# Splitting the experts' weights on GpSimd during the attention, and a reordered start of the FFN

## The chip, the cores and the metric

The kernel runs as one launch on the 8 cores of one Trainium2 chip. Nothing passes between the cores: each handles one half of one of four sequences. Cores 0 to 3 are on one die, 4 to 7 on the other. The metric is device time in microseconds of the slowest core. In the profile the engines are PE (TensorE), DVE (VectorE), ACT (ScalarE), POOL (GpSimd) and SP (SyncE, which only issues DMAs here).

## The reference, cut to what matters

One transformer layer with two post-norms, on x of 4 x 2048 x 256:

```python
x = layernorm(x + attention(x))        # 16 heads of 16, 32-token blocks; part of the block pairs exact, the rest by block means
logits = x @ router_w + router_bias    # 16 columns: 15 experts and the identity
probs = softmax(logits); top_w, top_i = top_k(probs, 2)
combine = one_hot(top_i) weighted by top_w / (sum(top_w) + 1e-6)
routed = combine[:, 15] * x
for e in range(15):                    # every expert on every token, weighted by combine
    routed += combine[:, e] * ((silu(x @ gate_w[e]) * (x @ up_w[e])) @ down_w[e])
shared = (silu(causal_conv3(x)) * (x @ shared_up)) @ shared_down
x = layernorm(x + shared + routed)
```

## The kernel before

Each core owns 1024 tokens (OWN_T) of a sequence and computes the keys and values of all 2048. Three functions follow one another, each a block in which every engine has its own instruction list and engines wait for each other by semaphores; between two blocks all engines meet.

`prepare` computes Q, K, V, the block means and the choice of block pairs. Its many working tiles (`search`, `low`, `work`, `ge`, `tie_rank`, `full_q` among them) are allocated separately.

`attend` goes through 16 heads of 32 steps. A step has one 128x512 tile of scores for the row maxima (PE, then `pair_max` on DVE at L917, one per two steps), and one tile of transposed scores for an earlier place (PE, exp on ACT at L895, product with V on PE). The exp side runs LAG = 44 steps behind. Once per head, when the maxima of head h are known (`mfull`, L921), POOL's list runs `rounding(h)` (three ops on 128x8), `shift(h)` (L840 and L845, two subtractions of 128x512), `low_max(h + 2)` and, at the top of the next head, `expand`. SP then stores the result of L840 with `store_shift` (L759), and goes on to load the next head's operands, masks, and at the end of its turn the gate and up weights of one expert (L804, L805) and in the last eight heads a tile of x (L808). In the last head DVE and PE also handle the two "halo" tokens ahead of the core's own, which the convolution needs.

`ffn` handles two chunks (`ch`) of 512 tokens. A chunk has 16 items: 15 experts and the shared convolution. To keep float32 accuracy, every product is three float16 products, hi x hi, hi x lo and lo x hi, so the weights and the activations must be split: hi = float16(64 w), lo = 64 w - hi. PE's list for item e is `up` (12 products of 512 columns, 24 for the last item; L1656, for the first item L1665 to L1670) and then `down` of item e - 2 (12 products of 256 columns; L1693 to L1695). `up` of item e waits for the product `h` (DVE, L1529) of item e - 2; `down` of an item waits for `h_lo` (POOL, L1310), and for `add_y` (DVE, L1537) of the item two before it, which empties its PSUM half. ACT gives silu (L1373) and `h_hi` (L1361).

The weights are split in the FFN itself: ACT writes hi and then 64 w over w (`split_gu` L1345 and L1346, `split_down` L1353 and L1354), POOL subtracts (L1292, L1297). Three experts' gate and up weights are split ahead of the first product, the rest are spread over the items of the first chunk. The down weights come by one DMA of 1920 KB at the start of the FFN (L1273).

The start of a chunk is `front_a` (x + att on DVE at L1430, then the variance), `root` (ACT, a Sqrt at L1318), `front_b` (normalise, L1412), the transposes (PE, L1604 in the first chunk) and their copies and splits, `front_c` (logits and their maximum) and `front_d` (softmax and choice of the two experts, L1496 to L1519, some 20 small DVE instructions). For the first chunk these stand ahead of the items, with the routing inside item 0; for the second they are spread over items 3 to 12 of the first chunk. In chunk 0 the code of DVE's items reads:

```python
h(ch, e, p)
if ch == 0 and e == 0:
    dve.wait_ge(route_ready, 1)
    front_c(0, routed)
    front_d(0, 0, 0)
if ch == 0 and e == 1:
    halo_columns()
if e == 0:
    ...   # ysum = x1 * comb[identity] + x1, L1562
if ch or e >= 2:
    add_y(*divmod(ch * ITEMS + e - 2, ITEMS))
```

ACT uses Exp, Sqrt and Silu, which need different tables; a table load (ACT_TABLE_LOAD) is put in automatically ahead of the first instruction that needs another one.

## Time and profile before

| | |
|---|---|
| time before, three runs | 613.65, 615.62, 634.64 us, median 615.62 |
| the profiled execution | 612.11 us, its slowest core's span 610.3 us |
| spans of the eight cores | 606.5 to 610.3 us |
| busy, of the span | PE 544.2 us (89%), DVE 493.9 (81%), ACT 400.6 (66%), POOL 165.1 (27%) |
| prepare | 0 to some 90 us |
| attention | some 90 to 446 us, heads at about 19.8 us each |
| FFN | 446 to 610 us: first chunk's items to 531, second's to 596, then the last sums and the store |

The profile is of one execution, of its slowest core. Times are us from the span's start. A timeline row reads: start, duration, engine, line, operation, output <- inputs with shapes, count of merged instructions, and in brackets the idle time of the engine before it and the instruction that ended that. PE's busy time is modelled: its instructions overlap. A row of stages reads: from:to, length, us busy (and instructions) of PE, PE's weight loads, DVE, ACT and POOL, the clock granted to PE as a share of the full one, the mean busy share of the DMA engines, GB/s.

### The profile page before, as it was taken

What the parts mean: (1) busy time and instruction counts of PE and PEld (TensorE: products, weight loads), DVE (VectorE), ACT (ScalarE), POOL (GpSimd) and SP (SyncE); (2) the same over time, 40 slices, a digit from 0 to 9 for tenths busy, and PEclk for the clock granted to TensorE, in tenths of its full rate; (3) what the DMA queues carried; (4) which work ended last, traced back from release to release, by engine and by line L of the source; (5) the groups of instructions that cost most, each with busy time, mean ns of one, the idle gap of its engine ahead of it and who ended that gap; (6) DMA issues with size and microseconds to landing.
All of it is one profiled execution on the core that took longest, in us unless ns stands there. A gap on an engine that the chain in (4) does not pass through costs nothing. (4 is left out here: it accounts for less than half of the span.)

```text
span 610.3 us, 12206 instructions; the slowest of 8 cores (606.5 to 610.3 us)
## 1 busy us (share of the span) xinstructions
PE 544.2 (89%) x4579; PEld 215.1 (35%) x4579; DVE 493.9 (81%) x836; ACT 400.6 (66%) x779; POOL 165.1 (27%) x224
## 2 busy tenths in 40 slices
PE   1967668999999999999999999999947999899993
PEld 0513431122323323232223222323224566466652
DVE  2588879989999999999899989992158787886555
ACT  1533110289899999999899989998756788242222
POOL 8242430210222012211221021102024677333221
PEclk9998995589999999999999999999969899999998
DMA  8332920037447753766457655741040000001000
GB/s 228 121 105 81 131 45 31 18 49 111 78 71 112 119 84 71 97 118 96 81 92 125 93 93 85 115 75 35 1 174 2 2 1 1 0 2 35 0 1 34
DMA packets 33280, 42.87 MB, mean 70 GB/s; under 512 B 8067, under 2 KB 23685, under 8 KB 33094
## 3 DMA queue, kind: packets, MB, share of 16 engines
q1 hardware_dynamic: 32582, 41.46, 36.6%
q10 hardware_dynamic: 640, 0.64, 0.5%
q8 instruction: 36, 0.59, 0.5%
q14 instruction: 22, 0.18, 0.1%
HBM read 33.02 MB, written 6.56 MB: 65 GB/s over the span
## 5 line engine op out<-in xcount | busy, mean ns | idle before, releaser
L917 DVE TENSOR_REDUCE mx<-s 128x1 f32<-128x1024 f32 x256 | 298.9, 1219 | 11.0 <-PE s L1040 8.7
L895 ACT ACTIVATE pt<-s 128x512 f32<-128x512 f32 x512 | 272.7, 600 | 35.8 <-PE s L1056 33.4
L1040 PE MATMUL s<-ka,qa 64*128 64x512 f16 x512 | 169.3, 407 | 5.5 <-DVE mx L917 2.7
L1080 PE MATMUL acc<-pt,v 128*32 128x256 f32 x2048 | 164.3, 393 | 0.8
L1056 PE MATMUL s<-qa,ka 64*128 64x512 f16 x512 | 160.6, 386 | 3.3 <-issue 2.9
L1080 PEld LDWEIGHTS acc<-pt,v 128*32 128x32 f32 x2048 | 40.9, 108 | 98.9 <-ACT pt L895 59.5
L1056 PEld LDWEIGHTS s<-qa,ka 64*128 64x128 f16 x512 | 36.4, 93 | 108.3 <-ACT pt L895 79.3
L827 POOL TENSOR_TENSOR mb<-mfull,down 128x8 f16<-128x8 f32 x16 | 3.5, 221 | 235.2 <-DVE mfull L921 235.2
L1373 ACT ACTIVATE sg<-gu 128x512 f32<-128x512 f32 x32 | 19.1, 596 | 60.3 <-PE gu L1656 59.0
L1310 POOL TENSOR_TENSOR h_lo<-hh,h_hi 128x512 f16<-128x512 f32 x32 | 37.1, 1161 | 72.4 <-ACT h_hi L1361 72.4
L1529 DVE TENSOR_TENSOR hh<-sg,gu 128x512 f32<-128x512 f32 x32 | 22.0, 686 | 36.7 <-issue 32.1
L1537 DVE SCALAR_TENSOR_TENSOR ysum<-yd,comb,ysum 128x256 f32<-128x256 f32 x120 | 49.7, 477 | 1.4 <-PE yd L1695 1.4
L1656 PE MATMUL gu<-x_hi,gu_hi 128*128 128x512 f16 x116 | 44.4, 383 | 2.5 <-DVE hh L1529 2.5
L1040 PEld LDWEIGHTS s<-ka,qa 64*128 64x128 f16 x512 | 35.3, 94 | 27.0 <-DVE mx L917 21.7
L1656 PE MATMUL gu<-x_lo,gu_hi 128*128 128x512 f16 x116 | 44.4, 383 | 0.0
L1656 PE MATMUL gu<-x_hi,gu_lo 128*128 128x512 f16 x116 | 44.3, 382 | 0.0
L1693 PE MATMUL yd<-down_hi,h_hi 128*128 128x256 f16 x120 | 33.0, 275 | 3.3 <-POOL h_lo L1310 3.3
L1694 PE MATMUL yd<-down_lo,h_hi 128*128 128x256 f16 x120 | 32.9, 274 | 0.0
L1695 PE MATMUL yd<-down_hi,h_lo 128*128 128x256 f16 x120 | 32.9, 274 | 0.0
L472 PE MATMUL ps_qk<-gu_w,wk 128*128 128x512 f32 x32 | 17.9, 671 | 12.9 <-DMA bias_qk<-in_bias_qk 12.9
L840 POOL TENSOR_TENSOR em<-em,sh 128x512 f16<-128x512 f16 x16 | 18.6, 1160 | 29.6 <-ACT sh L869 29.6
L383 DVE TENSOR_SCALAR_CACHE_REDUCE maskb<-norm,st 128x512 f16<-128x512 f32 x33 | 24.6, 746 | 1.2
(269 smaller groups left out, 603.8 us busy)
## 6 DMA issues: line engine op xcount, KB each, us to landing
qa<-s_q SPq DMA_DIRECT2D x96, 128.0 KB, 4.4
ka<-s_k SPq DMA_DIRECT2D x96, 64.0 KB, 4.6
qa<-em SPq DMA_DIRECT2D x134, 16.0 KB, 1.8
s_k<-parts SPq DMA_DIRECT2D x8, 256.0 KB, 2.1
s_wide<-em SPq DMA_DIRECT2D x15, 128.0 KB, 5.1
qa<-s_wide SPq DMA_DIRECT2D x30, 64.0 KB, 4.2
gu_w<-in_gate SPq DMA_DIRECT2D x15, 128.0 KB, 4.0
gu_w<-in_up SPq DMA_DIRECT2D x15, 128.0 KB, 4.6
```

The source lines that it names most:

```text
L383: nc.vector.tensor_scalar(maskb[:], norm[:], v, 0.0, ALU.is_ge, ALU.add, accum_out=CNT).then_inc(counted, 1)
L895: nc.scalar.activation(pt[:, tile % PTS], s2[:, entry % RINGS], ACT.Exp, scale=1.0 / SCORE_UNIT).then_inc(s2_free, 1)
L917: nc.vector.reduce_max(mx[:, h % TINY, tq, half:half + 1], s1[:, entry % 2].rearrange("p a k -> p (a k)"), AX_X).then_inc(s1_free, 1)
L1040: mm = nc.tensor.matmul(s1[:, entry % 2, w % 2], qa[0:ROWS, h % 2, kc, tq * P:(tq + 1) * P], ka[0:ROWS, h % 2, kc * CHUNK:(kc + 1) * CHUNK ...
L1056: nc.tensor.matmul(s2[:, entry % RINGS], ka[ROWS:P, h % 2, k * P:(k + 1) * P], qa[ROWS:P, h % 2, k // 4, c * CHUNK:(c + 1) * CHUNK], start ...
L1080: last = nc.tensor.matmul(acc[i * VW:(i + 1) * VW, h % 2], v[:, h, k], probs, start=(k == 0), stop=(k == KT - 1))
L1310: nc.gpsimd.tensor_tensor(h_lo[:, n % HRING], hh[:, n % ITEMS % 2], h_hi[:, n % HRING], ALU.subtract).then_inc(h_lo_ready, 1)
L1537: last = nc.vector.scalar_tensor_tensor(ysum[:, s, j], yd[:, e % 2, j], weight, ysum[:, s, j], ALU.mult, ALU.add)
L1656: last = nc.tensor.matmul(dst, w, x[:, s, a, c0:c0 + CHUNK], start=(i == 0), stop=(i == len(passes) - 1))
L1693: nc.tensor.matmul(yd[:, e % 2, j], h_hi[:, n % HRING, cols], hi, start=True, stop=False)
L1694: nc.tensor.matmul(yd[:, e % 2, j], h_hi[:, n % HRING, cols], lo, start=False, stop=False)
L1695: last = nc.tensor.matmul(yd[:, e % 2, j], h_lo[:, n % HRING, cols], hi, start=False, stop=True)
```

## The change

`gu_w` and `down_w` become tiles that live through attention and FFN. While the attention runs, SP also loads the down weights, one expert per head, behind its gate and up weights, and POOL splits one expert per head behind that head's `shift` and `low_max`: three instructions for gate and up (128x512) and three for down (128x256), each waiting for the one before. The halves hi and lo take the place of the float32 weight in the same bytes, so the FFN's separate tiles `gu_hi`, `gu_lo`, `down_hi`, `down_lo` go. The working tiles of `prepare` named above move onto the bytes of `down_w`; SP waits for the last store from them before the first weights.

In the FFN, ACT and POOL split only the shared item's weights (at items 4 and 6). `x + att` for heads 0 to 14 of both chunks is summed on DVE in the attention's last head (`residual`), in place in `xin`; `front_a` adds head 15 alone. `front_b` signals each of the four tiles, and the first transposes go tile by tile. ACT runs a throwaway Sqrt at the attention's end and throwaway Sqrt, Exp and Silu instructions ahead of and behind the places that need another table (`preload`). The routing of chunk 0 moves from item 0 behind `h` of item 1, and is cut in two by a `yield`, with `h` of item 2 between; the start of `ysum` moves to item 2, and `add_y` of item 0 from item 2 to item 3.

```diff
-        search = sb("search", [P, S_ALL])
+        early, taken = keep["early"], [0]
...
+        search = over_weights(S_ALL)
...
+        RESIDUAL_AT = ALL + 31
...
                     if h >= 1:
-                        sp.dma_start(gu_w[:, h - 1, 0], t["gate"][:, h - 1]).then_inc(w_in, 16)
-                        sp.dma_start(gu_w[:, h - 1, 1], t["up"][:, h - 1]).then_inc(w_in, 16)
+                        if h == 1:
+                            sp.wait_ge(out_stored, 16 * 3)
+                        for dst, src in ((gu_w[:, h - 1, 0], t["gate"]), (gu_w[:, h - 1, 1], t["up"]), (down_w[:, h - 1], t["down"])):
+                            sp.dma_start(dst, src[:, h - 1]).then_inc(w_in[(h - 1) % 2], 16)
...
+                def split(i, w, scaled):
+
+                    halves = w.bitcast(F16)
+                    hi, lo = halves[..., 0:D], halves[..., D:2 * D]
+                    nc.gpsimd.tensor_scalar(scaled, w, W_UNIT, None, ALU.mult).then_inc(split_done, 1)
+                    pool.wait_ge(split_done, 3 * i + 1)
+                    nc.gpsimd.tensor_copy(hi, scaled).then_inc(split_done, 1)
+                    pool.wait_ge(split_done, 3 * i + 2)
+                    nc.gpsimd.tensor_tensor(lo, scaled, hi, ALU.subtract).then_inc(split_done, 1)
+                    pool.wait_ge(split_done, 3 * i + 3)
+
+                def split_expert(e):
+
+                    pool.wait_ge(w_in[e % 2], 16 * 3 * (e // 2 + 1))
+                    split(2 * e, gu_w[:, e], scaled[:])
+                    split(2 * e + 1, down_w[:, e], scaled[:, 0])
...
                     shift(h)
                     if h + 2 < HEADS:
                         low_max(h + 2)
+                    if h >= 2:
+                        split_expert(h - 2)
+                split_expert(EXPERTS - 1)
+                pool.wait_ge(split_done, 3 * 2 * EXPERTS)
...
                 evacuate(HEADS - 1)
+                nc.scalar.activation(neg[:], identity[:, 0:1], ACT.Sqrt)
                 act.wait_ge(os_ready, HEADS)
...
+                def residual():
+
+                    dve.wait_ge(x_in, 16 * (OWN_T // P))
+                    dve.wait_ge(s1_free, S1["fold", HEADS - 2] + 1)
+                    for c in range(QCH):
+                        x = xin[:, c].rearrange("p j (h d) -> p j h d", h=HEADS)[:, :, 0:HEADS - 1]
+                        a = att[:, 0:HEADS - 1, c * 4:(c + 1) * 4].rearrange("p h j d -> p j h d")
+                        nc.vector.tensor_tensor(x, x, a, ALU.add).then_inc(residual_done, 1)
...
-                sp.dma_start(down_w[:], t["down"]).then_inc(down_in, 16)
...
-                for i in range(GU_AHEAD):
-                    split_gu(i)
-                for i in range(DOWN_AHEAD):
-                    split_down(i)
...
+                def preload(function):
+
+                    nc.scalar.activation(next(spare), eps[:], function)
+
                 def root(var, ready, done, count, s):
+                    preload(ACT.Sqrt)
                     act.wait_ge(ready, count)
                     nc.scalar.activation(std[:, s], var, ACT.Sqrt, bias=eps[:, 0:1]).then_inc(done, 1)
+                    if count > 1 or s:
+                        preload(ACT.Silu)
...
                 def front_exp(ch):
+                    preload(ACT.Exp)
                     act.wait_ge(logit_ready, ch + 1)
                     nc.scalar.activation(prob[:], prob[:], ACT.Exp).then_inc(exp_done, 1)
+                    preload(ACT.Silu)
...
                             front_exp(0)
-                            for i in range(DOWN_AHEAD):
-                                split_down(i)
                         if ch or e:
                             h_first(ch * ITEMS + e - 1)
...
-                        if ch == 0 and e + GU_AHEAD < ITEMS:
-                            split_gu(e + GU_AHEAD)
-                        if ch == 0 and e + DOWN_AHEAD < ITEMS:
-                            split_down(e + DOWN_AHEAD)
+                        if ch == 0 and e == SHARED_GU_AT:
+                            split_shared(0)
+                        if ch == 0 and e == SHARED_DOWN_AT:
+                            split_shared(1)
...
-                    nc.vector.tensor_tensor(x1[:, s].rearrange("p j (h d) -> p j h d", h=HEADS),
-                                            xin[:, s].rearrange("p j (h d) -> p j h d", h=HEADS), a, ALU.add).then_inc(seq, 1)
+                    x = xin[:, s, :, (HEADS - 1) * HD:]
+                    nc.vector.tensor_tensor(x, x, att[:, HEADS - 1, ch * TJ:(ch + 1) * TJ], ALU.add).then_inc(seq, 1)
...
                     step(nc.vector.reduce_sum(col[:, 0], gt[:], AX_X))
+                    yield
                     for j in range(TJ):
...
                             front_c(0, routed)
-                            front_d(0, 0, 0)
                         if ch == 0 and e == 1:
                             halo_columns()
-                        if e == 0:
-                            dve.wait_ge(x1_ready, ch + 1)
+                            rest = front_d(0, 0, 0)
+                            next(rest)
+                        if ch == 0 and e == 2:
+                            next(rest, None)
+                        if e == (0 if ch else 2):
+                            dve.wait_ge(x1_ready, (ch + 1) * TJ)
...
-                        if ch or e >= 2:
+                        if ch == 0 and e == 3:
+                            add_y(0, 0)
+                        if ch or e >= 3:
                             add_y(*divmod(ch * ITEMS + e - 2, ITEMS))
...
                 def first_turn():
-                    pe.wait_ge(x1_ready, 1)
-                    for a in range(HALVES):
-                        for j in range(TJ):
+                    for j in range(TJ):
+                        pe.wait_ge(x1_ready, j + 1)
+                        for a in range(HALVES):
                             last = nc.tensor.transpose(gu[:, 1, a, j * P:(j + 1) * P], x1[:, 0, j, a * P:(a + 1) * P], identity[:])
```

## Rows read from the trace of the kernel before

**Rows 1.** Stages of the span

```profile
106.00:430.00 324.00, 318.43 (x3288) 95.32 (x3286) 299.84 (x315) 280.20 (x555) 55.10 (x107) 0.97 0.53 86
...
446.00:458.00 12.00, 4.89 (x18) 2.60 (x19) 7.56 (x21) 7.47 (x12) 3.48 (x4) 0.57 0.62 221
...
531.00:596.00 65.00, 65.00 (x399) 38.57 (x397) 41.96 (x98) 20.67 (x36) 18.50 (x16) 1.00 0.03 9
```

**Rows 2.** Timeline from the attention's end to the first products

```profile
446.42 1.22 DVE L1430 TENSOR_TENSOR x<-xin,att 128x1024 f32<-128x1024 f32 x1 [0.72 <-PEq L733]
...
449.58 1.28 ACT L1318 ACT_TABLE_LOAD   x1
...
451.42 1.38 DVE L1412 TENSOR_SCALAR x<-x,mv,rstd 128x256 f32<-128x256 f32 x4
...
452.86 1.97 PE L1604 MATMUL gu<-identity,x 128*128 128x128 f32 x8 [7.91 <-DVE x L1412]
...
454.86 0.69 DVE L1443 COPY xT<-gu 128x512 f32<-128x512 f32 x1 [2.06 <-PE gu L1604]
```

**Rows 3.** Timeline of PE in the FFN's first chunk

```profile
468.00 0.28 PE L1693 MATMUL yd<-down_hi,h_hi 128*128 128x256 f16 x1 [1.82 <-POOL h_lo L1310]
...
471.94 0.39 PE L1656 MATMUL gu<-x_hi,gu_hi 128*128 128x512 f16 x1 [2.45 <-DVE hh L1529]
...
477.53 0.38 PE L1656 MATMUL gu<-x_hi,gu_hi 128*128 128x512 f16 x1
...
481.43 0.38 PE L1656 MATMUL gu<-x_hi,gu_hi 128*128 128x512 f16 x1
...
488.42 0.28 PE L1693 MATMUL yd<-down_hi,h_hi 128*128 128x256 f16 x1 [0.33 <-POOL h_lo L1310]
...
525.53 0.39 PE L1656 MATMUL gu<-x_hi,sh_hi 128*128 128x512 f16 x1 [1.82 <-DVE hh L1529]
```

**Rows 4.** One microsecond as a stage, columns as in Rows 1

```profile
473.00:474.00 1.00, 1.00 (x4) 0.34 (x3) 1.00 (x4) 1.00 (x4) 1.00 (x2) 0.65 0.00 0
```

**Rows 5.** Timeline of DVE, routing of both chunks

```profile
461.44 0.22 DVE L1496 TENSOR_REDUCE col<-prob 128x4 f32<-128x64 f32 x1 [0.32 <-ACT prob L1365]
...
463.83 1.86 DVE L1509 TENSOR_TENSOR_SCAN rank<-eq 128x16 f32<-128x16 f32 x4
...
466.96 1.06 DVE L1517 TENSOR_TENSOR comb<-gt,col 128x64 f32<-128x64 f32 x1
...
469.14 2.01 DVE L1562 SCALAR_TENSOR_TENSOR ysum<-x,comb 128x256 f32<-128x256 f32 x4
...
518.10 1.82 DVE L1498 TENSOR_TENSOR prob<-prob,col 128x64 f32<-128x64 f32 x1
...
522.57 0.45 DVE L1509 TENSOR_TENSOR_SCAN rank<-eq 128x16 f32<-128x16 f32 x4
...
524.29 0.23 DVE L1517 TENSOR_TENSOR comb<-gt,col 128x64 f32<-128x64 f32 x1
```

**Rows 6.** Timeline of POOL in the first chunk

```profile
466.79 1.15 POOL L1310 TENSOR_TENSOR h_lo<-hh,h_hi 128x512 f16<-128x512 f32 x1 [1.24 <-ACT h_hi L1361]
```

**Rows 7.** Timeline of POOL in one head of the attention

```profile
195.69 1.05 POOL L845 TENSOR_TENSOR low_arg<-low_t,sh 128x512 f32<-128x512 f32 x1
...
211.55 0.20 POOL L827 TENSOR_TENSOR mb<-mfull,down 128x8 f16<-128x8 f32 x1 [14.01 <-DVE mfull L921]
```

**Rows 8.** POOL's groups by line (count, us busy, mean ns, idle before)

```profile
L1292 POOL TENSOR_TENSOR gu_lo<-gu_w,gu_hi 128x512 f16<-128x512 f32 x15 | 17.3, 1159 | 1.6 <-ACT gu_w L1346 1.6
```

**Rows 9.** Who SP waited for (us in total, times, longest us)

```profile
SPq L759 <- POOL em L840: 109.6, 16, 18.6
```

**Rows 10.** Timeline of DVE in the attention

```profile
194.35 9.20 DVE L917 TENSOR_REDUCE mx<-s 128x1 f32<-128x1024 f32 x8 [0.23 <-PE s L1040]
...
444.98 0.16 DVE L927 SCALAR_TENSOR_TENSOR den<-me,s 128x8 f32<-128x8 f32 x1 [9.35 <-PE s L1096]
```

**Rows 11.** The page's costliest groups

```profile
L917 DVE TENSOR_REDUCE mx<-s 128x1 f32<-128x1024 f32 x256 | 298.9, 1219 | 11.0 <-PE s L1040 8.7
```

More of the change, by code:

```diff
@@ L114, in prepare @@
         halo_bd = sb("halo_bd", [P, HALVES, HALO, HEADS])
-        low = sb("low", [P, SEGW])
+        low = over_weights(SEGW)
         norm = sb("norm", [P, SEGW])
-        work = sb("work", [P, SEGW])
-        ge = sb("ge", [P, SEGW])
-        tie_rank = sb("tie_rank", [P, SEGW])
+        work = over_weights(SEGW)
+        ge = over_weights(SEGW)
+        tie_rank = over_weights(SEGW)
         maskb = sb("maskb", [P, SEGW], F16)
@@ L598, in _, with attend @@
                 own_blocks(low_at_ps, low, small[:, C_SEL:C_SEL + P // 2]).then_inc(low_ready, 1)
-def attend(nc, t, scr, keep, att, gu_w, w_in, xin, x_in):
+def attend(nc, t, scr, keep, att, gu_w, down_w, w_in, xin, x_in):
     with ExitStack() as ctx:
@@ L1013, in _ @@
                         halo_variance()
+                    if step == RESIDUAL_AT:
+                        residual()
                 normalise(HEADS - 1)
@@ L1176, in _, with ffn @@
                 fold(HEADS - 1)
-def ffn(nc, t, att, xh, hmv, hflag, identity, out, gu_w, w_in, xin, x_in):
+def ffn(nc, t, att, xh, hmv, hflag, identity, out, gu_w, down_w, xin):
     with ExitStack() as ctx:
@@ L1207, in ffn @@
         hstd = sb("hstd", [HALO, 2])
-        eps = sb("eps", [P, 1])
+        eps, idle = sb("eps", [P, 1]), sb("idle", [P, 12])
+        spare = (idle[:, i:i + 1] for i in range(12))
         x1 = sb("x1", [P, 2, TJ, D])
@@ L1391, in chunk @@
                             front_exp(ch + 1)
-                for i in range(GU_AHEAD):
-                    split_gu(i)
                 front_ln(0, 0)
                 nc.scalar.activation(hstd[:, 0:1], hmv[:, 1:2], ACT.Sqrt, bias=eps[0:HALO, 0:1]).then_inc(halo_std, 1)
+                preload(ACT.Silu)
                 first_turn()
@@ L1413, in normalise @@
                                                        ALU.subtract, ALU.mult)
+                        if tile_ready is not None:
+                            last.then_inc(tile_ready, 1)
                     return last
@@ L1582, in chunk @@
                             if e == 12:
-                                front_d(ch + 1, 1 - s, base)
+                                for part in front_d(ch + 1, 1 - s, base):
+                                    pass
                 front_a(0, 0, 0)
@@ L1648, in up @@
                         pe.wait_ge(x_lo_ready, ch + 1)
-                    if ch == 0:
-                        pe.wait_ge(gu_lo_ready, e + 1)
+                    if ch == 0 and e == EXPERTS:
+                        pe.wait_ge(shared_lo_ready, 1)
                     def product(dst, terms):
@@ L1683, in down @@
                     pe.wait_ge(yd_free, n + 1)
-                    if ch == 0:
-                        pe.wait_ge(down_lo_ready, e + 1)
+                    if ch == 0 and e == EXPERTS:
+                        pe.wait_ge(shared_lo_ready, 2)
                     if n == 1:
@@ L1762, in build @@
         gu_w = sb("gu_w", [P, EXPERTS, 2, D])
+        down_w = sb("down_w", [INNER, EXPERTS, D])
         xin = sb("xin", [P, QCH, CHUNK // P, D])
-        w_in, x_in = (ctx.enter_context(nc.semaphore(n)) for n in ("ffn_w_in", "ffn_x_in"))
+        w_in = [ctx.enter_context(nc.semaphore(f"ffn_w_in{k}")) for k in range(2)]
+        x_in = ctx.enter_context(nc.semaphore("ffn_x_in"))
         with ExitStack() as inner:
@@ L1793, in build @@
             prepare(nc, t, scr, keep)
-            attend(nc, t, scr, keep, att, gu_w, w_in, xin, x_in)
-        ffn(nc, t, att, xh, hmv, hflag, identity, out, gu_w, w_in, xin, x_in)
+            attend(nc, t, scr, keep, att, gu_w, down_w, w_in, xin, x_in)
+        ffn(nc, t, att, xh, hmv, hflag, identity, out, gu_w, down_w, xin)
 def kernel(L0_attn_X, L0_attn_Wq, L0_attn_bq, L0_attn_Wk, L0_attn_bk, L0_attn_Wv, L0_attn_bv, L0_ffn_router_w,
```

80 lines of the change are left out of this document (35 added, 45 removed).

## The prediction

> **What bounds the kernel now.** I read the stages first, then the chain of waits from the end backwards, then each engine's timeline where the chain changed engine. The reader is to see in the stages [rows 1] that three parts have three different limits. In the attention PE is busy 318.4 of 324 us and DVE 299.8, POOL only 55.1. In the second chunk of the FFN PE is busy all of 65 us at the full clock (2.4 GHz): nothing there can be won without fewer products, and the change takes none away. Between them, from 446 to 458 us, PE works 4.9 of 12 us at a granted clock of 0.57. So the time that can be won lies between 446 and 531 us.
>
> The front is one chain [rows 2]: x + att (1.22 us on DVE), statistics, a table load on ACT that begins at 449.58 and takes 1.28, the normalisation at 451.42 (1.38), eight transposes at 452.86 (1.97), and only at 454.86 the first copy on DVE that leads to the low halves. ACT's three splits end where the load begins, just as the variance is there, so they and the variance are late together; taking one away alone would win nothing.
>
> In the first chunk I look for PE's idle time [rows 3]. Undisturbed items begin 3.90 us apart (477.53, 481.43). Against this PE loses 1.82 us ahead of 468.00, 2.45 ahead of 471.94, 0.33 ahead of 488.42 and 1.82 ahead of 525.53. And the item that begins at 471.94 takes 5.59 us to the next one, 1.69 too many: after those two gaps the clock is at half rate for a while, 0.65 on average in the microsecond at 473 [rows 4]. These five make 8.1 us. The two large gaps come from DVE: it does the routing of chunk 0 from 461.44 on and `ysum` (469.14, 2.01 us) before the product `h` of item 1, the 0.8 us that end at 471.94 [rows 3, 5]. The routing takes so long because some of its instructions stand still: `comb` takes 1.06 us at 466.96 and 0.23 at 524.29, `prob` 1.82 at 518.10, the four scans 1.86 at 463.83 and 0.45 at 522.57 [rows 5]. The long `comb` ends at 468.02, just behind POOL's h_lo (466.79 + 1.15 = 467.94) [rows 6]: an instruction with two SBUF inputs waits until POOL's instruction is over.
>
> **The change, part by part.** *Splits on POOL.* Six instructions per head. A subtraction of 128x512 takes 1.16 us [rows 8]. The multiplication and the copy have no row at this shape and type; from below I take them at half of that (one input), from above at the whole: 3.5 to 5.2 us per expert with the half-size three. I take 5.2, nearest to the two-input rows. They begin behind `low_arg` (195.69 + 1.05) and POOL then has 14.0 us with nothing to do before `rounding` of the next head [rows 7]. So they cost nothing, at up to 14 us per head; above that each us is paid once in each of 13 heads. Queued behind them are `expand` and through it SP's store of the masks; SP reaches that store some ten us after the shift, behind 8 stores and 14 loads, so 5.2 us are covered there too. The last expert's split begins after its load, behind the last shift at about 417 us, and the attention ends at 446.
>
> *The added load.* One 128 KB DMA per head at the end of SP's turn, some 0.45 us of issue. SP afterwards waits for POOL's shift, 109.6 us in 16 heads or 6.9 each [rows 9], and that covers the issue and the transfer. If the cover were gone, the stores that PE's scores need would come 0.5 us later, at most 7 us in all. The one 1920 KB load leaves the FFN's start; nothing there waited for it alone.
>
> *Residual.* Two additions of 960 elements, 1.22 x 960/1024 = 1.15 us each, on DVE in the last head, where DVE then waits 9.35 us for the last fold [rows 10]. Free. If that wait were gone, 2.3 us.
>
> *The front.* The addition of 64 elements per row is the size of `comb`: 0.23 us instead of 1.22 wins 1.0. The Sqrt table is there already: 1.28. ACT's splits are off the path. The normalisation so begins 2.3 us earlier, at 449.1. With tile-wise signals PE starts after 0.35 us rather than 1.38 and is bound by its own 1.97; the last transpose wins 1.05. Sum 3.35 us. Bounds: 2.4, if the half clock (0.57 in this stretch) lasts one us further into the first products, as PE starts earlier; 3.8, if the copies on ACT come in step with the transposes. ACT's extra table load at the attention's end takes 1.28 us beside DVE's last three instructions from 444.98; I count 0 for it, 0.15 at worst. The other preloads I count at 0 within 0.2: a load that is needed already begins as soon as ACT has finished the instruction before.
>
> *Chunk 0.* `h` of item 1 no longer waits for the routing: the gap ahead of 468.00 and the one ahead of 471.94 go in their present form, and with them the half clock, 1.82 + 2.45 + 1.69 = 5.96 us. What is late next is `down` of item 2: it needs `add_y(0)`, which now stands behind routing, `ysum` and `h` of item 3. I follow DVE from `h` of item 1, some 460.8 on the shifted clock: halo columns 0.4, first part of the routing 2.4 (461.44 to 463.83), `h` 0.7, second part 2.2 to 5.3 (from the scans to the end of `comb`'s scaling, chunk 1 and chunk 0), `ysum` 2.0 at most, `h` 0.7, `add_y` as four instructions of the size of `ysum`, 1.7. That is 470.9 to 474.0. PE, at 3.90 an item, comes to it at 470.5. A gap of 0.4 to 3.5 us remains; POOL has one instruction of 1.15 us per item left instead of three, so I take 1.4, nearer to the undisturbed end. The 0.33 us ahead of 488.42 go (ACT has no splits ahead of the second Sqrt, and the variance comes earlier). Of the 1.82 ahead of 525.53 I keep 0.1: `prob` alone wins 1.6 when POOL no longer splits. The shared item's two splits stand at items 4 and 6, where PE runs two items ahead. Won in chunk 0: 8.1 - 1.4 - 0.1 = 6.6 us.
>
> *Sum.* 3.35 + 6.6 = 10.0 us; nothing in the attention, nothing in the second chunk or the end. The profiled execution took 612.11 us (span 610.3 and 1.8 around it), so the same execution would take 602.1. The median of the three runs shown is 3.5 us above the profiled one, the lowest 1.5 above; with 2.4 for that the forecast is 604.5 us.
>
> **A rule against this change.** The long `comb` [rows 5, 6] shows what POOL's work can cost DVE, and the change puts some 78 us of such work beside an engine that is 93% busy. The Trainium skill (GPSIMD Engine Reference, section Key points) says that GpSimd shares its SBUF interfaces with VectorE and that they collide for VectorE instructions in a two-port mode or with two SBUF inputs. By that rule the trace agrees for `comb`, and the row maxima, with one input in PSUM, are outside it.
>
> **The rivals.** (1) *Slower: the splits hold up the row maxima.* Mechanism: a DVE instruction of the attention waits for the end of POOL's instruction, as `comb` does. Place: the maxima at the beginning of each head. DVE has 24.2 us free in 16 heads, 1.5 per head. It decides from 1.5 + 10.0/15 = 2.2 us of waiting per head; if DVE stood still for all 5.2 us, 15 x 3.7 = 55 us are paid and the time is 604.5 + 55 = 660. For it: `comb`, `prob`. Against it: eight maxima follow one another in 9.20 us, 1.15 each, while POOL does the shift and `low_arg` in the same stretch [rows 7, 10], no longer than the mean of 1.219 over all [rows 11]. Chance 0.04; a partial form (the four small instructions per head that read SBUF, up to 1.16 each) 0.05, at 608 to 630.
> (2) *The routing stays the bound.* `add_y(0)` is late by the full 3.5 us, the clock falls again as at 473 and takes 1.7: 10.0 - 2.1 - 1.7 = 6.2 won, 608.3 us. For it: the order of DVE's list. Against it: POOL is nearly idle there. Chance 0.18.
> (3) *No gap remains.* 3.8 + 8.1 = 11.9 won and up to 0.5 from small waits, 602 us. For it: the chunk after it shows PE without a gap [rows 1]. Chance 0.16.
> (4) *The change doesn't do what it says:* the multiplication on POOL takes several times the rows, the splits reach the FFN, and PE waits for weights there. Six instructions would have to take over 14 us. 612 to 618 us, chance 0.03.
>
> **How the numbers follow.** The forecast has 0.54, with its own range of 602 to 607. With the bounds of the front (1 us down, 0.45 up), the gap (2.1 down, 1.4 up), the added load (part of its 7 us) and 1.5 us between executions, the range is 600 to 611. A change of under 2% is about what a measurement of this kernel can't tell from none; 2% of 615.62 is 12.3 us, to 603.3. The forecast is at 1.8%, so faster by over 2% takes most of rival 3 and a part of the forecast's spread, 0.24; slower by over 2% (above 628) takes rival 1 and a little more, 0.05; within 2% has 0.71.
>
> **What would show it.** Right: attention of the same length, heads at 19.8 us with POOL idle at each `rounding`; the normalisation 2.3 us earlier after the FFN's start (446.42 to 451.42 before), with no table load right ahead of it; first chunk with PE gaps of about 1.5 us in all, the one at `down` of item 2 ended by `add_y`; no half clock after the first products; the second chunk unchanged. Wrong: longer maxima or scores waiting for shift stores in the attention; `comb` and the scans again above a us; POOL's multiplication far above 1.16 us.

## The result and the profile after

The changed kernel takes 606.6 us (median of four runs, 604.6 to 607.5). Its ratio to the kernel before is 0.9865, with a 95% interval of 0.9815 to 0.9914; in a second set of runs it took 607.2 us and the ratio was 0.9907 (0.9875 to 0.9939). So it is faster by about 1%, within the 2% that the forecast called "within 2%", and 2 us above the forecast of 604.5. In some executions, mostly of the kernel before and of the one with its order alone changed, the cores of one die or of both ran at a lower granted clock throughout; they are left out of the times and ratios given here, and of the runs that change the order alone only the undisturbed cores are read.

The whole time carries the prepare and attention stages, whose end lies between 442.7 and 450.3 us over the cores of all runs. The measure used below is therefore **the length of the FFN**: from POOL's first instruction in it to the core's last instruction, as a mean over eight cores. Before it is 162.97 us (162.4 to 162.9 on six cores, 164.1 and 164.2 on cores 6 and 2), after it 156.61 (155.7 to 157.4). The change won 6.4 us where 10.0 were predicted. The ratios alone, 8.3 us (5.3 to 11.4) in the first set and 5.7 (3.7 to 7.7) in the second, could not tell these two apart.

The stages of the profile after, on its slowest core (core 1), with the columns of [rows 1]; the attention, the front, one stretch of the second chunk:

```profile
106.00:430.00 324.00, 318.29 (x3264) 94.74 (x3268) 302.25 (x316) 279.81 (x554) 129.59 (x193) 0.97 0.55 92
...
449.00:457.00 8.00, 4.17 (x16) 2.36 (x16) 6.18 (x20) 3.37 (x7) 0.01 (x1) 0.57 0.30 88
...
525.00:590.00 65.00, 65.00 (x397) 38.60 (x396) 41.85 (x98) 20.90 (x37) 18.51 (x16) 1.00 0.03 9
```

POOL is busy 129.6 us in the attention instead of 55.1 [rows 1], and PE is not: 318.3 against 318.4. In the second chunk PE is busy all of 65 us, as before. The row maxima keep their mean (last line below), and the split of one expert stands where POOL had nothing to do. POOL's timeline in one head:

```profile
199.83 1.49 POOL L867 TENSOR_SCALAR scaled<-gu_w 128x512 f32<-128x512 f32 x1
201.38 0.61 POOL L869 CAST gu_w<-scaled 128x512 f16<-128x512 f32 x1
202.08 1.17 POOL L871 TENSOR_TENSOR gu_w<-scaled,gu_w 128x512 f16<-128x512 f32 x1
...
214.45 0.20 POOL L840 TENSOR_TENSOR mb<-mfull,down 128x8 f16<-128x8 f32 x1 [8.37 <-DVE mfull L956]
```

```profile
L952 DVE TENSOR_REDUCE mx<-s 128x1 f32<-128x1024 f32 x256 | 299.0, 1219 | 11.1 <-PE s L1087 8.7
```

The last line is the group of row maxima: 1219 ns as in [rows 11]. POOL's idle time ahead of `rounding` falls from 14.01 us [rows 7] to 8.37.

The front, from the attention's end to the first copy, answers to [rows 2]. DVE:

```profile
449.13 0.23 DVE L1459 TENSOR_TENSOR xin<-xin,att 128x64 f32<-128x64 f32 x1 [0.72 <-PEq L744]
...
451.80 1.38 DVE L1440 TENSOR_SCALAR x<-xin,mv,rstd 128x256 f32<-128x256 f32 x4
...
454.27 0.69 DVE L1471 COPY xT<-gu 128x512 f32<-128x512 f32 x1 [1.09 <-PE gu L1639]
```

From the first addition to the normalisation 2.67 us instead of 5.00, to the first copy 5.14 instead of 8.44: 3.30 won, where the prediction had 3.35. PE's first product gains less, 2.66 us; why is said further down.

PE in the first chunk, the idle times that answer to [rows 3]:

```profile
475.04 0.27 PE L1729 MATMUL yd<-down_w,h_hi 128*128 128x256 f16 x1 [1.65 <-DVE ysum L1566]
481.21 0.39 PE L1692 MATMUL gu<-x_hi,gu_w 128*128 128x512 f16 x1 [0.79 <-DVE hh L1558]
484.72 0.28 PE L1729 MATMUL yd<-down_w,h_hi 128*128 128x256 f16 x1 [0.74 <-POOL h_lo L1342]
```

The four gaps of before (1.82, 2.45, 0.33, 1.82, together 6.42) are gone. Three others stand there, 3.18 us, on each of the eight cores. The first is the one that was predicted, `down` of item 2 behind `add_y(0)`. The other two come from a place that was not, where `front_a` of the second chunk on DVE meets the split of the shared item's weights on POOL and ACT.

```profile
476.63 2.09 DVE L1459 TENSOR_TENSOR xin<-xin,att 128x64 f32<-128x64 f32 x1
...
480.50 0.66 DVE L1558 TENSOR_TENSOR hh<-sg,gu 128x512 f32<-128x512 f32 x1
```

```profile
476.51 2.13 POOL L1334 TENSOR_TENSOR sh_lo<-sh_w,sh_hi 128x1024 f16<-128x1024 f32 x1 [0.73 <-ACT sh_w L1383]
...
483.51 1.15 POOL L1342 TENSOR_TENSOR h_lo<-hh,h_hi 128x512 f16<-128x512 f32 x1 [4.87 <-ACT h_hi L1390]
```

The same 64-element addition that took 0.23 us in the front takes 2.09 here: it begins 0.12 us behind POOL's `sh_lo` and ends 0.08 behind its end. The product `h` of item 4 comes late by that much, and PE waits. The Trainium skill (SBUF — State Buffer, section "SBUF: two separate sides") says that the pair of ports which DVE and GpSimd share is held by whoever starts first for its whole instruction, DVE needing it for instructions with two SBUF inputs or in a two-port mode. By that rule the trace agrees: 2.09 us beside an instruction of 2.13.

### The profile page after: what moved, and what is told of

It reads as the page before. It is cut to its first block and busy times, and to the rows that moved or that the text cites. A ratio compares the mean times of both kernels' runs of the same rounds, so it can differ in the third digit from the quotient of the medians.

```text
span 604.6 us, 12226 instructions; the slowest of 8 cores (601.5 to 604.6 us)
## 1 busy us (share of the span) xinstructions
PE 545.0 (90%) x4579; PEld 216.8 (36%) x4579; DVE 489.4 (81%) x838; ACT 379.7 (63%) x733; POOL 215.8 (36%) x284
## 5 line engine op out<-in xcount | busy, mean ns | idle before, releaser
L952 DVE TENSOR_REDUCE mx<-s 128x1 f32<-128x1024 f32 x256 | 299.0, 1219 | 11.1 <-PE s L1087 8.7
L1692 PE MATMUL gu<-x_hi,gu_w 128*128 128x512 f16 x232 | 73.6, 378 | 0.8 <-DVE hh L1558 0.8
L1692 PE MATMUL gu<-x_lo,gu_w 128*128 128x512 f16 x116 | 43.9, 379 | 0.0
L1729 PE MATMUL yd<-down_w,h_hi 128*128 128x256 f16 x120 | 32.7, 273 | 3.5 <-POOL h_lo L1342 1.9
L1730 PE MATMUL yd<-down_w,h_hi 128*128 128x256 f16 x120 | 32.7, 273 | 0.0
L1731 PE MATMUL yd<-down_w,h_lo 128*128 128x256 f16 x120 | 32.7, 273 | 0.0
L1692 PEld LDWEIGHTS gu<-x_hi,gu_w 128*128 128x128 f16 x232 | 22.6, 98 | 25.6 <-DVE hh L1558 1.1
L480 PE MATMUL ps_qk<-gu_w,wk 128*128 128x512 f32 x32 | 19.5, 722 | 13.0 <-DMA bias_qk<-in_bias_qk 13.0
```

The source lines that it names most:

```text
L952: nc.vector.reduce_max(mx[:, h % TINY, tq, half:half + 1], s1[:, entry % 2].rearrange("p a k -> p (a k)"), AX_X).then_inc(s1_free, 1)
L1692: last = nc.tensor.matmul(dst, w, x[:, s, a, c0:c0 + CHUNK], start=(i == 0), stop=(i == len(passes) - 1))
L1729: nc.tensor.matmul(yd[:, e % 2, j], h_hi[:, n % HRING, cols], hi, start=True, stop=False)
L1730: nc.tensor.matmul(yd[:, e % 2, j], h_hi[:, n % HRING, cols], lo, start=False, stop=False)
L1731: last = nc.tensor.matmul(yd[:, e % 2, j], h_lo[:, n % HRING, cols], hi, start=False, stop=True)
```

## The experiments

**The routing in one piece again.** The changed kernel with DVE's old order in the first chunk: routing and `ysum` in item 0, `add_y(0)` at item 2. Everything else stays.

```diff
                             front_c(0, routed)
+                            for part in front_d(0, 0, 0):
+                                pass
                         if ch == 0 and e == 1:
                             halo_columns()
-                            rest = front_d(0, 0, 0)
-                            next(rest)
-                        if ch == 0 and e == 2:
-                            next(rest, None)
-                        if e == (0 if ch else 2):
+                        if e == 0:
...
-                        if ch == 0 and e == 3:
-                            add_y(0, 0)
-                        if ch or e >= 3:
+                        if ch or e >= 2:
```

> The changed kernel with one part undone: the routing of chunk 0 stands again in one piece in item 0 ahead of h of item 1, the start of ysum and add_y of item 0 where they were before. Measure: the FFN's length of each core, from POOL's memset at its start to the end of the span, mean of eight cores: 163.0 us before, 156.6 changed. Theory (the routing was slow because POOL's splits held up DVE; with them gone its place matters little): routing and ysum take some 6.6 us after the exp, h of item 1 comes 1.5 us late for PE, and the gap of 1.65 ahead of down of item 2 goes instead: 156 to 157.5 us. Rival (the order is what removed the two gaps of 4.3 us): 160 to 161 us.

Measured: FFN 154.96 us, below every expectation, and 1.65 under the changed kernel. One execution took 604.5 us. PE's idle times in the first chunk, core 5:

```profile
464.58 0.39 PE L1688 MATMUL gu<-x_hi,gu_w 128*128 128x512 f16 x1 [1.41 <-DVE hh L1558]
...
479.81 0.28 PE L1725 MATMUL yd<-down_w,h_hi 128*128 128x256 f16 x1 [0.76 <-POOL h_lo L1342]
```

They sum to 2.17 us, 1.0 less than with the new order. Most of the rest of the 1.65 lies in the first products (from the first one to `up` of item 1 5.17 us in the mean instead of 5.61) and goes with the clock, below. The gap ahead of `up` of item 2, 2.45 us before [rows 3], is 1.41 although nothing was done about it. DVE's routing on the same core, first and last of its second part:

```profile
457.12 0.22 DVE L1524 TENSOR_REDUCE col<-prob 128x4 f32<-128x64 f32 x1 [0.32 <-ACT prob L1395]
...
461.64 0.22 DVE L1546 TENSOR_TENSOR comb<-gt,col 128x64 f32<-128x64 f32 x1
```

4.74 us from the sum to the end of `comb`, against 6.58 before [rows 5], in the same order with the same instructions. What follows: but for the 1.41 us, the gaps did not go because the order changed, but because most of POOL's and ACT's work had left the first chunk. The collision of `front_a(1)` needs the new order too: here the same addition begins at 470.39, ahead of `sh_lo` (474.37), takes 0.22 us, and the gap of 0.79 is not there. The one of 0.74 stays (0.76 on this core). So it does not hang on that addition alone: here ACT goes from its two shared splits (472.30 to 474.29) straight into the table load for the second chunk's root.

**The new order alone.** The kernel before with only DVE's new order in the first chunk (the reverse of the diff above). It ran twice.

> The kernel before with one part of the change alone: only the order on DVE (routing in two parts behind h of items 1 and 2, ysum at item 2, add_y of item 0 at item 3); weights split by ACT and POOL in the FFN as before. Theory: routing remains slow (some 7 us or more), the wait moves from h of item 1 to add_y of item 0, 3 to 4 us ahead of down of item 2; FFN 161.5 to 163.5 us. Rival (the order alone removes the gaps): 158 to 160 us.

Measured: 166.3 to 167.7 us on six cores, 4.0 us longer in the mean than before on the same cores: above both expectations.

> The kernel before with the new order on DVE in the first chunk alone (routing cut in two around h of item 2, ysum at item 2, add_y of item 0 at item 3). An earlier look gave FFNs of 166.3 to 167.7 us on six cores, against 162.4 to 164.2 before. Theory (the order without POOL's idleness moves the wait to add_y of item 0, 5.3 us, and brings the half clock behind it): FFN 166 to 168, 0.4 to 0.9% slower than before. Rival (the prediction's: the order takes both large gaps away): FFN 157 to 159, 0.6 to 0.9% faster.

Measured: 167.3 to 167.7 us on cores 4 to 7 (162.4 to 164.1 before on the same cores), 4.7 us longer in the mean: as the theory had it. PE on core 5, and DVE ahead of it:

```profile
468.56 0.28 PE L1700 MATMUL yd<-down_hi,h_hi 128*128 128x256 f16 x1 [1.82 <-POOL h_lo L1310]
...
481.84 0.37 PE L1700 MATMUL yd<-down_hi,h_hi 128*128 128x256 f16 x1 [5.30 <-issue]
```

```profile
480.09 3.35 DVE L1538 SCALAR_TENSOR_TENSOR ysum<-yd,comb,ysum 128x256 f32<-128x256 f32 x8
```

The first four of these eight are `add_y(0)` and end near 481.76, just ahead of the `down` of item 2 at 481.84: the 5.30 us, though the view names no releaser, are the wait that the prediction had for this place, and it is larger than the gap of 2.45 that the order took away. The 1.82 us ahead of the first `down` are still there. After the 5.30 the clock falls for some products, 0.83 in the mean of this stretch:

```profile
473.41:493.41 20.00, 14.70 (x73) 7.93 (x72) 18.86 (x52) 11.45 (x22) 8.76 (x9) 0.83 0.00 1
```

So the new order is a loss with POOL and ACT at work (4 to 5 us) and, by the first experiment, a loss without (1.0 us of gaps).

**POOL made busy again.** The first experiment's kernel, and three subtractions of 128x512 on POOL that begin with the second part of the routing and that nothing reads.

```diff
+                    if n == 0:
+                        pool.wait_ge(logit_ready, 1)
+                        for k in range(3):
+                            nc.gpsimd.tensor_tensor(extra[:, k], att_32[:, k], att_32[:, k + 1], ALU.subtract)
                     pool.wait_ge(h_hi_ready, n + 1)
```

> The changed kernel with the routing in one piece in item 0, as before, and three extra subtractions of 128x512 on POOL that begin with the routing's second part and that nothing reads. Without them this order had an FFN of 155.0, the gap ahead of up of item 2 was 1.42, and the routing took 6.03 us from the logits' addition to the end of comb; before the change it took 8.72. Theory (POOL's instructions, not the order on DVE, made the routing long): the routing takes 8 to 9.5 us again, the gap ahead of up of item 2 grows to 3.5 to 5, the FFN to 157 to 159. Rival (the ACT splits or the order made the gap): the routing stays at 6 to 6.5, FFN 155 to 155.5.

Measured: FFN 158.96 us, 4.0 more. By the measure of the expectation the routing takes 8.11 us (6.03 without the three); from the softmax's sum to the end of `comb` 6.83 us (4.74 without, 6.58 before [rows 5]). The gap ahead of `up` of item 2 is 3.42, a little under the expected 3.5 to 5. POOL, DVE and PE on core 5:

```profile
459.73 3.71 POOL L1346 TENSOR_TENSOR extra<-att 128x512 f16<-128x512 f32 x3 [11.79 <-DVE prob L1514]
463.40 1.16 POOL L1348 TENSOR_TENSOR h_lo<-hh,h_hi 128x512 f16<-128x512 f32 x1
```

```profile
462.22 1.30 DVE L1539 TENSOR_TENSOR eq<-prob,top 128x64 f32<-128x64 f32 x1
463.44 1.13 DVE L1540 TENSOR_TENSOR col<-top 128x4 f32<-128x4 f32 x1
```

```profile
469.51 0.61 PE L1694 MATMUL gu<-x_hi,gu_w 128*128 128x512 f16 x1 [3.42 <-DVE hh L1564]
```

`eq` ends at 463.52 as the three end (463.44), the subtraction of 128x4 behind it at 464.57 as `h_lo` does (464.56). The gap grows by 2.0 us. The first product behind it takes 0.61 us and not 0.39, PE's clock having fallen in the gap; the stretch from `up` of item 1 to `up` of the shared item grows by 3.8 us in the mean of the cores (62.8 instead of 59.1), so some 1.7 us go with that clock. POOL's instructions, and neither the order nor ACT, made the routing long.

**Three multiplications per split.** Each of POOL's two multiplications per head is done three times.

```diff
-                    nc.gpsimd.tensor_scalar(scaled, w, W_UNIT, None, ALU.mult).then_inc(split_done, 1)
+                    for k in range(3):
+                        nc.gpsimd.tensor_scalar(scaled, w, W_UNIT, None, ALU.mult).then_inc(split_done, 1)
...
```

> The changed kernel with the multiplication of each split done three times instead of once, which adds some 4.7 us of POOL work to each of 15 heads (5.2 now). Theory (POOL's splits in the attention are free until POOL's free 8.4 us per head are used up, and they don't hold up the row maxima): head pitch 19.8 us as before and changed, start of the FFN at 446 us within 1.5, FFN 156.6 within 0.7. Rival (POOL's work holds up DVE in the attention by its SBUF port): heads longer by 0.3 us or more each, FFN start at 450 us or later.

Measured: FFN 156.52 us, one execution 604.6. POOL on core 5 is busy 196 us from 106 to 430 (131 with the change alone) and still waits 3.37 us for each `rounding`:

```profile
195.68 4.63 POOL L868 TENSOR_SCALAR scaled<-gu_w 128x512 f32<-128x512 f32 x3
...
210.29 0.20 POOL L840 TENSOR_TENSOR mb<-mfull,down 128x8 f16<-128x8 f32 x1 [3.37 <-DVE mfull L957]
```

PE's busy time there is 318.6 us, as ever. The splits are free, and so are another 5 us per head.

**The shared splits two items later.** The changed kernel, one line:

```diff
-        SHARED_GU_AT, SHARED_DOWN_AT = 4, 6
+        SHARED_GU_AT, SHARED_DOWN_AT = 6, 7
```

> The changed kernel with one number pair changed: the shared item's weights are split at items 6 and 7 instead of 4 and 6. In the changed kernel the addition of 64 elements in front_a of the second chunk takes 2.09 us at item 3 because POOL's subtraction of 128x1024 (2.13 us) runs, and PE then waits 0.79 us for h of item 4 and 0.74 us for h_lo of item 4. Theory: both waits come from that place; addition 0.25 us, both gaps gone, FFN 1.5 us shorter, 155.1 us. Rival (the waits come from the table loads around the Sqrt and from DVE's list being late anyway): one or both gaps stay, FFN 156 to 156.6 us.

Measured: FFN 154.18 us, 2.4 under the changed kernel, one execution 603.2. Only the gap of 1.65 is left in the first chunk; the addition of `front_a(1)` is back at 0.23 (core 5):

```profile
473.32 0.23 DVE L1459 TENSOR_TENSOR xin<-xin,att 128x64 f32<-128x64 f32 x1
```

From `up` of item 1 to `up` of the shared item PE takes 58.37 us instead of 60.24, 1.87 of the 2.4 us for the two gaps; the rest lies in the first products (4.96 instead of 5.61 in the mean) and goes with the clock.

**No tables ahead.** The changed kernel without the throwaway Sqrt, Exp and Silu (seven lines taken out).

> The changed kernel without any of the throwaway Sqrt, Exp and Silu instructions that load tables ahead. Measure: length of the FFN, from POOL's first instruction in it to the end of the core, mean of eight cores (changed kernel 156.6, before 163.0). Theory (the prediction's): only the Sqrt at the attention's end wins, its 1.28 us load comes back ahead of the normalisation, FFN 157.9; the others are worth 0.2 at most. Rival: the Exp and Silu loads stand on the routing's path as well, 1.3 us each, FFN 159 to 160.5.

Measured: FFN 157.72 us, 1.1 more. The table load is back ahead of the root and PE waits 5.95 instead of 4.61 us for its transposes (core 0):

```profile
449.34 1.28 ACT L1353 ACT_TABLE_LOAD   x1 [4.36 <-DVE mv L1446]
```

```profile
451.64 1.97 PE L1632 MATMUL gu<-identity,x 128*128 128x128 f32 x8 [5.95 <-DVE x L1433]
```

The gaps in the first chunk are the same three within 0.1. So the one load ahead of the first Sqrt is worth its 1.3 us and the others nothing.

**x + att whole in the FFN.** The changed kernel without `residual`; `front_a` adds 128x1024 again.

```diff
-                    if step == RESIDUAL_AT:
-                        residual()
...
-                    x = xin[:, s, :, (HEADS - 1) * HD:]
-                    nc.vector.tensor_tensor(x, x, att[:, HEADS - 1, ch * TJ:(ch + 1) * TJ], ALU.add).then_inc(seq, 1)
+                    x = xin[:, s].rearrange("p j (h d) -> p j h d", h=HEADS)
+                    a = att[:, :, ch * TJ:(ch + 1) * TJ].rearrange("p h j d -> p j h d")
+                    nc.vector.tensor_tensor(x, x, a, ALU.add).then_inc(seq, 1)
```

> The changed kernel with x + att summed whole in the FFN again, as before, and not in the attention's last head. Theory: 1.0 us comes back in the front (1.22 instead of 0.23), the second chunk's sum delays DVE in items 3 and 4 by 1.2 at most; FFN 157.6 to 158.6. Rival: the sum was beside the ACT splits and their load and is hidden again by them; FFN 156.6 to 156.9.

Measured: FFN 159.06 us, 2.45 more, above the theory's range. PE waits 5.62 us ahead of the transposes instead of 4.61, and 1.79 instead of 0.79 behind `front_a(1)`, whose addition takes 3.10 us beside `sh_lo` (core 0):

```profile
478.02 3.10 DVE L1458 TENSOR_TENSOR xin<-xin,att 128x1024 f32<-128x1024 f32 x1
```

```profile
452.57 1.97 PE L1638 MATMUL gu<-identity,x 128*128 128x128 f32 x8 [5.62 <-DVE x L1438]
...
483.60 0.39 PE L1691 MATMUL gu<-x_hi,gu_w 128*128 128x512 f16 x1 [1.79 <-DVE hh L1557]
```

So the sum in the last head is worth 1.0 us in the front, as predicted, and another 1.0 in the first chunk, where it would meet `sh_lo`. The remaining 0.4 goes with a clock that rose late in the front on every core of this run (0.59 to 0.64 in the 8 us from the transposes on).

**Without a gap.** From these: the routing in one piece, `ysum` behind `h` of item 1, the shared splits at items 6 and 7.

```diff
-                        if e == 0:
+                        if e == (0 if ch else 1):
...
-        SHARED_GU_AT, SHARED_DOWN_AT = 4, 6
+        SHARED_GU_AT, SHARED_DOWN_AT = 6, 7
```

(The first line stands against the first experiment's kernel.)

> The changed kernel with the routing back in one piece in item 0 (as before), the start of ysum behind the product h of item 1, add_y of item 0 at item 2, and the shared splits at items 6 and 7. Theory: of the two gaps left with the routing in one piece (1.42 ahead of up of item 2, ended by h, behind ysum's 1.67; 0.74 at item 5, from the shared split) both go, 155.0 - 2.2 = 152.8. Rival: add_y of item 0 takes the place of h as the last one, and down of item 2 waits 0.8 to 1.5: 153.6 to 154.3.

Measured: FFN 152.73 us, 152.0 on the fastest core; PE has no gap at all between its first product and the end of the first chunk.

**Times side by side.** The changed kernel, the one without a gap, and that one with PE kept at work between the two blocks:

```diff
+                for k in range(6):
+                    nc.tensor.matmul(s2[:, 0, 0:P], identity[:], identity[:], start=True, stop=True)
...
+                for k in range(12):
+                    nc.tensor.matmul(yd[:, 0, 0, 0:P], identity[:], identity[:], start=True, stop=True)
                 first_turn()
```

> The changed kernel itself, timed beside the next three. Expected: 604.5 to 607.5 us, the ratio to before 0.985 to 0.990, the FFN 156 to 157.

> The changed kernel with the routing in one piece in item 0, ysum behind the product h of item 1, the shared splits at items 6 and 7. FFN 152.7 by one look, 3.9 under the changed kernel. Theory: all of the 3.9 us shows in the time, 600.5 to 603.5 us and 0.6% under the changed kernel. Rival: the spread of the attention between executions covers it, within 0.2%.

> The kernel of e2 with 6 idle matmuls of the identity behind the last product of the attention and 12 ahead of the first transposes of the FFN, which nothing reads. Theory (PE's clock is at half in the front because PE has nothing to do between the blocks): the transposes and the first products run at the full clock, the eight transposes take 1.0 to 1.3 instead of 1.97 and the eight cores are alike; FFN 150.5 to 151.8. Rival: PE falls idle between the blocks anyway and the clock with it; transposes 1.97, FFN 152 to 153.5 with the cores as unlike as before.

| | time, median us (executions) | ratio to before | FFN us, mean and span of the cores |
|---|---|---|---|
| changed kernel | 607.18 (6) | 0.9907 (0.9875 to 0.9939) | 156.19 (155.7 to 157.1) |
| without a gap | 602.90 (4) | 0.9836 (0.9801 to 0.9872) | 152.72 (152.1 to 153.6) |
| PE kept at work | 601.66 (6) | 0.9825 (0.9784 to 0.9865) | 151.53 (151.4 to 151.7) |

The 3.5 us of FFN show in the time: 4.3 between the first two medians. The idle matmuls win another 1.2 us of FFN, 1.2 of the time, and make the cores alike. The 8 us from the transposes on, core 4 of the two kernels (without a gap, one of the two cores on which the clock rose latest; then with the idle matmuls), and the transposes of the latter:

```profile
450.37:454.37 4.00, 3.43 (x12) 2.12 (x13) 2.80 (x6) 2.17 (x4) 0.00 (x0) 0.50 0.42 141
454.37:458.37 4.00, 4.00 (x18) 2.12 (x17) 1.25 (x5) 0.70 (x2) 0.00 (x0) 0.68 0.00 0
```

```profile
447.82:451.82 4.00, 3.30 (x16) 1.51 (x16) 3.36 (x7) 2.16 (x4) 0.00 (x0) 1.00 0.33 121
451.82:455.82 4.00, 3.80 (x26) 2.78 (x27) 1.96 (x7) 2.34 (x4) 0.00 (x0) 1.00 0.00 0
```

```profile
447.82 1.41 PE L1637 MATMUL gu<-identity,x 128*128 128x128 f32 x8 [0.25 <-DVE x L1442]
449.90 0.38 PE L1699 MATMUL gu<-x_hi,gu_w 128*128 128x512 f16 x1 [0.67 <-ACT x_hi L1367]
```

The granted clock stays at 1.00 (2.4 GHz) where it was 0.50 (1.2 GHz) and 0.68, because PE worked up to the transposes. They now take 1.41 us: the expected 1.0 to 1.3 was too low, as they follow the normalisation's four tiles, which take DVE 1.38.

## Why the prediction was right and wrong

The time fell into the range and the way was right, but the win was 6.4 us and not 10.0. The step that failed is the first chunk, 6.6 us predicted and 3.8 won: a half clock of 1.69 us was counted that the mean core has at 0.4, the shared item's splits were counted at nothing and cost 1.9, and the order, given as the reason for the end of the two large gaps (4.3 us), accounts for 1.4 of them and brings 2.4 elsewhere. The front was 2.66 us and not 3.35. Point by point:

- **The splits on POOL: right.** 5.2 us per expert were taken; they are 1.49 + 0.61 + 1.17 + 0.85 + 0.40 + 0.67 = 5.19. Two errors cancel in it: the multiplication takes 1.49 us, above the bound of 1.16, and the copy 0.61, about half. The cover is there (8.37 us left) and tripling the multiplications cost nothing. Rivals 1 and 4 fall. Rival 2's 6.2 us are near the measured 6.4 by luck: the gap at `add_y(0)` is 1.65 and not 3.5, and the clock does not fall behind it. Rival 3's chunk without a gap was reached only with the order put back.
- **The front: 2.66 of 3.35.** To the copy on DVE, where the prediction's chain ends, it is right: 3.30, with 1.0 for the sum and 1.3 for the table (both taken away singly), the rest put down to the transposes by tile, which were not tested alone. But PE's first product waits for ACT's high half, and that gained less. ACT and PE before (core 6), then after (core 1):

```profile
454.01 0.60 ACT L1326 ACTIVATE x_hi<-gu 128x512 f16<-128x512 f32 x1 [2.65 <-PE gu L1604]
454.75 0.59 PE L1665 MATMUL gu<-x_hi,gu_hi 128*128 128x512 f16 x1
```

```profile
454.06 0.60 ACT L1365 ACTIVATE x_hi<-gu 128x512 f16<-128x512 f32 x1 [0.81 <-PE gu L1639]
454.80 0.58 PE L1701 MATMUL gu<-x_hi,gu_w 128*128 128x512 f16 x1 [0.56 <-ACT x_hi L1365]
```

  Before, the first four transposes made up one half, and ACT began on it 1.15 us behind the first of them. Tile by tile both halves are complete only with the last tile: 1.80 us, and PE waits 0.56. These 0.65 us are not in the prediction's sum.
- **The clock in the front.** The bound for a longer half clock came true on some cores. The FFN's length follows it: in the changed kernel's profile cores 1, 4 and 7 have 0.77 to 0.78 as granted clock in the 8 us from the transposes on and an FFN of 155.7 to 156.0; cores 0, 3 and 5 have 0.58 to 0.59 and 157.2 to 157.4. Which cores these are changes between runs.
- **"These five make 8.1 us", with 1.69 for a half clock: wrong.** It was read from the slowest core alone. On cores 2 and 6 of the kernel before, the stretch from `up` of item 2 to the `down` behind the gap of 0.33 takes 16.48 us, on the other six 14.80, with the clock at full: the row below is core 5 of the kernel before, the microsecond that answers to [rows 4]. The loss of an average core is 0.4 us.

```profile
471.29:472.29 1.00, 1.00 (x6) 0.48 (x5) 1.00 (x4) 1.00 (x4) 1.00 (x2) 1.00 0.00 0
```

- **"`h` of item 1 no longer waits for the routing": the gaps went, but mostly not for this reason.** With the order put back they stay away (but for 1.41) and the FFN is 1.65 us shorter; with the order alone the 1.82 us stay, the 2.45 become 5.30 at another place, and the FFN is 4 to 5 us longer. Of the 2.45 us, 1.0 went with POOL's work: with POOL nearly idle and the old order 1.41 are left, with POOL made busy again it is 3.42. The 1.41 do hang on the order, on `ysum` ahead of `h` of item 1; they go as well when `ysum` alone moves, as in the kernel without a gap. For the 1.82 us ahead of 468.00 the trace before shows the path, ACT on core 6:

```profile
461.31 0.40 ACT L1353 ACTIVATE down_hi<-down_w 128x256 f16<-128x256 f32 x1
...
463.88 0.40 ACT L1354 ACTIVATE down_w<-down_w 128x256 f32<-128x256 f32 x1
464.30 1.28 ACT L1373 ACT_TABLE_LOAD   x1
...
466.09 0.62 ACT L1361 ACTIVATE h_hi<-hh 128x512 f16<-128x512 f32 x1
```

  Eight splits and the table load stand ahead of `h_hi` in ACT's list, and POOL's `h_lo`, which PE waits for, had to wait 1.24 us for it [rows 6]. The changed kernel has no splits there; POOL made busy does not bring this gap back. A run with ACT's splits alone is not there. The prediction had the rows for both in hand and still gave the win to the order. For its 1.41 us the order brought the gap of 1.65 at `add_y(0)`, which the prediction did foresee (1.4), and moved `front_a(1)` beside `sh_lo` (0.79).
- **"The shared item's two splits stand at items 4 and 6, where PE runs two items ahead": wrong,** 1.53 us of gaps, 1.87 in PE's list. The prediction looked at PE's lead and not at what else stands in DVE's and ACT's lists at that place. The collision it described for `comb` happened again, with `front_a(1)`.
- The gap ahead of item 15 (0.1 kept): gone. With the order alone it is still there, 1.82 us; whether POOL's or ACT's splits made it was not tested. Attention, second chunk, other table loads (0): as predicted.

The FFN in four stretches of PE's list, mean of the eight cores:

| stretch | before, us | after, us | won |
|---|---|---|---|
| start of the FFN to PE's first product | 8.55 | 5.89 | 2.66 |
| from there to `up` of item 1 | 5.52 (5.4 to 5.9) | 5.61 (4.8 to 6.4) | -0.09 |
| from there to `up` of the shared item | 64.07 (63.65 on six cores) | 60.24 | 3.83 |
| the rest, second chunk and end | 84.83 | 84.88 | -0.05 |

In the third stretch the kernel without a gap takes 56.55 us. Against it the gaps of before (6.42) cost 7.10, those of after (3.18) cost 3.69, the two of the first experiment (2.17) 2.51: each costs 0.17 us more than the idle time shown. So of the 2.8 us missing in this stretch 1.27 are the half clock (1.69 less 0.42) and 1.87 the shared splits; 0.42 are the wider gap at `add_y(0)`; the other way go 0.68 that the four gaps were worth more and the 0.1 kept for item 15. The rest of what is missing is the front, 0.69 and 0.09 for its clock.

What stays open: why the clock rises later on some cores than on others with the same instructions. That PE's idleness ahead of the transposes is the condition is shown, since with PE at work no core has it; what chooses the cores is not. Open, too, is how much of the 1.82 us at the first `down` and at item 15 ACT's splits made and how much POOL's.

## What to carry to other kernels

A gap that ends on a long chain has two cures, to move the chain or to find what makes it long; when some of its instructions take several times their usual time, look beside them for the other engine's long instruction first, since a new order only moves the wait. When work is put on POOL or left there, check each DVE instruction in the same stretch that has two inputs in SBUF or multiplies one by a constant, the single leftovers too, and what stands behind ACT's part: the shared item's splits at the wrong items cost 1.9 us. And a loss read from one core's trace is worth what the other cores' traces say.

## What the runs showed of the hardware that was not expected

- POOL's multiplication with a constant, one input, float32, takes 1.49 us for 128x512 and its two-input subtraction 1.17. The Trainium skill (GPSIMD Engine Reference, section 4.1 "Engine selection") calls one-input work on GpSimd roughly line-rate and two-input work about twice as slow as VectorE. The trace differs for the multiplication, which is the slower of the two here; the copy to float16 takes 0.61, and a two-input product of this size on DVE 0.69.
- A DVE addition of 64 elements per row took 0.23 us alone and 2.09 us beside a POOL instruction of 2.13. One-input instructions differ: the row maxima show no such stretch (1219 ns with POOL busy 55 and 130 us), but the scaling of `comb`, 0.19 us in the changed kernel (core 1), took 1.05 in the kernel before (core 6), to 0.05 us behind the end of POOL's `gu_lo`:

```profile
468.06 1.05 DVE L1519 TENSOR_SCALAR comb<-comb 128x60 f32<-128x60 f32 x1
```

```profile
467.90 1.16 POOL L1292 TENSOR_TENSOR gu_lo<-gu_w,gu_hi 128x512 f16<-128x512 f32 x1
```

- In the changed kernel PE's granted clock was 0.50 to 0.56 on all cores in the first 4 us from the transposes on, after 4.6 us in which PE waited for them, and 1.00 on all of them when idle matmuls (1.55 us behind the attention's last product, 2.92 ahead of the transposes) filled that time.
